# One whole fp32 score product for a head's narrow tile, squares turned behind sums, and norms and masks dealt out anew, in an attention and mixture-of-experts layer

**Profiler page.** How to read it: one execution, slowest core, us unless ns; L and a number is a source line. 1 busy time by engine, 2 the same in 40 slices (tenths; PEclk the granted TensorE clock), 3 DMA queues, 4 the chain that set the end, 5 groups by cost and what they waited for, 6 DMA issues and landing times.

```text
span 649.7 us, 10204 instructions
## 1 busy us (share of the span) xinstructions
PE 634.4 (98%) x3228; PEld 530.3 (82%) x3228; DVE 511.0 (79%) x986; ACT 429.2 (66%) x526; POOL 91.9 (14%) x118
## 2 busy tenths in 40 slices
PE   8999999999999999999999999999999999999994
PEld 5887888888888888888888667888888888888883
DVE  3558999989999899998999986666666666666675
ACT  6599999899888998989977464333333333333333
POOL 1224212222222212222021310000000000000001
PEclk9999999999999999999999999999999999999998
DMA  7032121101211021110020100111111111111101
GB/s 258 1 98 66 66 66 35 33 6 62 66 34 33 2 66 34 34 34 1 34 84 1 33 10 25 55 48 48 42 47 46 43 48 48 48 48 48 48 26 65
DMA packets 25606, 30.72 MB, mean 47 GB/s; under 512 B 7392, under 2 KB 21856, under 8 KB 25568
## 3 DMA queue, kind: packets, MB, share of 16 engines
q1 hardware_dynamic: 25008, 29.86, 15.2%
q10 hardware_dynamic: 560, 0.39, 0.2%
HBM read 29.13 MB, written 1.12 MB: 47 GB/s over the span
## 4 chain that ended last, share of the span: by engine, by line
PE 89%; DVE 5%; ACT 2%; issue 2%; POOL 1%; DVEq 0%; ACTq 0%; POOLq 0%
PE psum_attn L1399 64%; PE psum_attn L1670 20%; PE psum_attn L1445 4%; DVE res L1056 1%; DVE prob_sum L1009 1%; DVE prob_lo L923 1%; DVE stats L1226 1%; POOL rstd L585 1%; PE psum_attn L1395 1%; ACT capped L678 0%; ACT v_all L811 0%; ACT k_norm L811 0%; DVE key_sum L1036 0%; ACT prob L700 0%; PE psum_attn L1463 0%
## 5 line engine op out<-in xcount | busy, mean ns | idle before, releaser
L858 ACT ACTIVATE capped<-psum_attn,b 128x1024 f32<-128x1024 f32 x44 | 49.1, 1117 | 147.2 <-PE psum_attn L1399 147.2
L1264 DVE TENSOR_TENSOR qT_lo<-prob,qT_hi 128x1024 fp32r<-128x1024 f32 x43 | 52.7, 1226 | 75.7 <-ACT qT_hi L867 75.7
L1399 PE MATMUL psum_attn<-x_hi,wq_hi 128*128 128x512 f32 x244 | 96.0, 393 | 0.3 <-ACT capped L847 0.3
L1399 PE MATMUL psum_attn<-x_hi,wq_lo 128*128 128x512 f32 x244 | 95.4, 391 | 0.0
L1399 PE MATMUL psum_attn<-x_lo,wq_hi 128*128 128x512 f32 x244 | 95.4, 391 | 0.0
L700 ACT ACTIVATE prob<-capped 128x1024 f32<-128x1024 f32 (+1 forms) x80 | 77.8, 972 | 10.0 <-DVE prob_sum L1009 2.8
L678 ACT ACTIVATE capped<-psum_attn 128x1024 f32<-128x1024 f32 (+1 forms) x80 | 75.1, 939 | 7.9 <-PE psum_attn L1399 7.1
L1670 PE MATMUL psum_attn<-qT_hi,wq_hi 128*128 128x512 f32 x184 | 72.9, 396 | 0.6 <-DVE qT_lo L923 0.6
L1670 PE MATMUL psum_attn<-qT_lo,wq_hi 128*128 128x512 f32 x184 | 72.7, 395 | 0.0
L1670 PE MATMUL psum_attn<-qT_hi,wq_lo 128*128 128x512 f32 x184 | 72.5, 394 | 0.0
L923 DVE TENSOR_TENSOR prob_lo<-prob,prob_hi 128x1024 fp32r<-128x1024 f32 (+1 forms) x59 | 67.8, 1149 | 4.3 <-ACT prob_hi L710 4.2
(11 more groups left out here) (170 smaller groups left out, 1374.6 us busy)
## 6 DMA issues: line engine op xcount, KB each, us to landing
wq_raw<-in_w SPq DMA_DIRECT2D x92, 128.0 KB, 2.0
rinv_all<-rinv SPq DMA_DIRECT2D x16, 512.0 KB, 4.0
wq_raw<-in_wq SPq DMA_DIRECT2D x4, 512.0 KB, 5.0
wo_raw<-in_wo SPq DMA_DIRECT2D x4, 512.0 KB, 4.4
prob_sum<-in_xT SPq DMA_DIRECT2D x2, 512.0 KB, 4.5
res<-in_x SPq DMA_DIRECT2D x1, 1024.0 KB, 10.0
oT_lo<-rinv SPq DMA_DIRECT2D x2, 512.0 KB, 3.8
capped<-in_wkv SPq DMA_DIRECT2D x1, 512.0 KB, 6.6
```

The lines of the kernel that those rows point to most:

```text
L858: nc.scalar.activation(hidden[:, s, :], slot[s], ACT.Relu, bias=bias).then_inc(relu_done.sem, 1)
L1264: nc.vector.tensor_tensor(h_lo[:, s, :], gated[:, s, :], f32(h_hi[:, s, :]), ALU.subtract).then_inc(h_split.sem, 1)
L1399: mm = nc.tensor.matmul(out, stationary, moving, start=first and j == 0, stop=final and j == len(passes) - 1, skip_group_check=True)
```

**Timings so far.**

- median of 3 runs: 650.81 us (650.78 to 651.34)
- the profiled execution: 651.51 us, span 649.7 us
- TensorE busy (PE): 634.4 us, 98%
- VectorE busy (DVE): 511.0 us, 79%
- ScalarE busy (ACT): 429.2 us, 66%
- GpSimd busy (POOL): 91.9 us, 14%
- granted TensorE clock: 0.997 of full speed
- chain that ended last: PE 89%, DVE 5%, ACT 2%, issue 2%, POOL 1%

**Task.**

```python
q = _rmsnorm((x @ wq.T).reshape(b, t, H, HD).transpose(0, 2, 1, 3), q_gamma)
k = _rmsnorm((x @ wk.T).reshape(b, t, KVH, HD).transpose(0, 2, 1, 3), k_gamma)
v = (x @ wv.T).reshape(b, t, KVH, HD).transpose(0, 2, 1, 3)
k, v = jnp.repeat(k, G, axis=1), jnp.repeat(v, G, axis=1)
attn = jnp.einsum('bhtd,bhsd->bhts', q, k) * SCALE
attn = CAP * jnp.tanh(attn / CAP)
attn = jax.nn.softmax(jnp.where(causal, -jnp.inf, attn), axis=-1)
out = jnp.einsum('bhts,bhsd->bhtd', attn, v).transpose(0, 2, 1, 3).reshape(b, t, H * HD) @ wo.T
x = _layernorm(x + out)
# shared experts, then routed ones with gates from the top 6 of softmax(x @ router_w + router_b)
x = _layernorm(x + (shared_out + routed_out))
```

**Change tried.** In heads 1 to 15 the score tile of 128 by 128 in the first step is one whole fp32 product of `k_norm` and `q_norm`, in place of three passes; VectorE waits for these scores before it writes the next `q_norm`. For heads 2 to 13 the first half of the squares (of the head two ahead) is turned behind the key sums in `late` of step 1, no longer in `early`, and summed by VectorE in step 2. The last head's masks move from VectorE to GpSimd. The split of the first expert weights moves to the last step or two of head 14 and the first step of head 15. Of the first layer norm, tiles 2 and 3 move from ScalarE to VectorE. TensorE's first, discarded products read zeros that VectorE writes, and are nine in place of seven on the identity that GpSimd makes.

```diff
--- before.py
+++ after.py
@@ -167,7 +167,9 @@
 NSTEPS = NWHOLE + NROUTED
 FIRST, LAST = NWHOLE + 2, NSTEPS - 2
 ROUNDS = (LAST - FIRST) // 2
-NORM_ACT = (6, 6)
+
+NORM_ACT = ((0, 1, 4, 5), (0, 1, 2, 3, 4, 5))
+NORM_DVE = tuple(tuple(i for i in range(NT) if i not in tiles) for tiles in NORM_ACT)
 assert FIRST % 2 == 0 and (LAST - FIRST) % 2 == 0
 
 MIXED, WHOLE = 0, (1, 2)
...
...
@@ -526,13 +527,9 @@
         def _(pool):
             nc.gpsimd.memset(minus_half[:], -0.5).then_inc(consts.sem, 1)
             nc.gpsimd.memset(ident[:], 0.0).then_inc(consts.sem, 1)
-            nc.gpsimd.memset(causal[:], 0.0).then_inc(consts.sem, 1)
-            pool.wait_ge(consts.sem, consts.at(2))
+            pool.wait_ge(consts.sem, consts.at(1))
             nc.gpsimd.affine_select(out=ident[:], in_=ident[:], compare_op=ALU.not_equal, fill=1.0, base=0,
                                     pattern=[[-1, P]], channel_multiplier=1).then_inc(consts.sem, 1)
-
-            nc.gpsimd.affine_select(out=causal[:], in_=causal[:], compare_op=ALU.is_ge, fill=MASKED, base=0,
-                                    pattern=[[0, 2], [1, P]], channel_multiplier=-1).then_inc(mask_made.sem, 1)
             def inverse_root(t):
                 pool.wait_ge(q_var_done.sem, q_var_done.at(t))
                 if 1 <= t <= SPREAD:
@@ -552,28 +549,41 @@
                                                    pattern=[[0, blocks], [1, P]], channel_multiplier=-1)
                 last.then_inc(masked.sem, 1)
 
+            def mixed_lo_part():
+                pool.wait_ge(mixed_hi_done.sem, mixed_hi_done.at(0))
+                nc.gpsimd.tensor_tensor(mixed_lo, mixed_raw, f32(mixed_hi), ALU.subtract).then_inc(mixed_split.sem, 1)
+
+            def w1_lo_part(step):
+                pool.wait_ge(w1_hi_done.sem, w1_hi_done.value(0, step))
+                nc.gpsimd.tensor_tensor(w1_lo[:, step], w1_raw[:, step], f32(w1_hi[:, step]),
+                                        ALU.subtract).then_inc(w1_split.sem, 1)
+
+            def w2_lo_part(step):
+                pool.wait_ge(w2_hi_done.sem, w2_hi_done.value(0, step))
+                nc.gpsimd.tensor_tensor(w2_lo[:, step], w2_raw[:, step], f32(w2_hi[:, step]),
+                                        ALU.subtract).then_inc(w2_split.sem, 1)
+
             for t in range(len(FRONT) - 1):
                 inverse_root(t)
             mask(0)
             inverse_root(len(FRONT) - 1)
-            for n in range(STEPS - NSTEP):
+            for n in range(STEPS):
                 h, i = divmod(n, NSTEP)
-                if n + 2 < STEPS - NSTEP and masks_of(n + 2):
+                if n + 2 < STEPS and masks_of(n + 2):
                     mask(n + 2)
+
+                if h == H - 2 and i == 3:
+                    mixed_lo_part()
+                if h == H - 2 and i == 4:
+                    for step in range(NWHOLE):
+                        w1_lo_part(step)
+                if h == H - 1 and i == 0:
+                    for step in range(NWHOLE):
+                        w2_lo_part(step)
                 if i == 2 and h + 2 < H:
                     inverse_root(nth(h + 2))
 
 
-            pool.wait_ge(mixed_hi_done.sem, mixed_hi_done.at(0))
-            nc.gpsimd.tensor_tensor(mixed_lo, mixed_raw, f32(mixed_hi), ALU.subtract).then_inc(mixed_split.sem, 1)
-            for step in range(NWHOLE):
-                pool.wait_ge(w1_hi_done.sem, w1_hi_done.value(0, step))
-                nc.gpsimd.tensor_tensor(w1_lo[:, step], w1_raw[:, step], f32(w1_hi[:, step]),
-                                        ALU.subtract).then_inc(w1_split.sem, 1)
-            for step in range(NWHOLE):
-                pool.wait_ge(w2_hi_done.sem, w2_hi_done.value(0, step))
-                nc.gpsimd.tensor_tensor(w2_lo[:, step], w2_raw[:, step], f32(w2_hi[:, step]),
-                                        ALU.subtract).then_inc(w2_split.sem, 1)
 
             pool.wait_ge(q_turned.sem, q_turned.at(NB * nth(H - 1) + 1))
             nc.gpsimd.memset(logits[:, :, NE:], PADDING).then_inc(padded.sem, 1)
@@ -681,10 +691,8 @@
             def exp(n):
                 w = width_of(n)
                 act.wait_ge(tanh_done.sem, tanh_done.at(n))
-                if masks_of(n) and n < STEPS - NSTEP:
+                if masks_of(n):
                     act.wait_ge(masked.sem, masked.at(mask_event(n)))
-                elif masks_of(n):
-                    act.wait_ge(last_masked.sem, last_masked.at(mask_event(n) - mask_event(STEPS - NSTEP)))
                 if n < 2:
 
                     act.wait_ge(q_turned.sem, q_turned.at(NB * (4 - n) + 1))
@@ -786,12 +794,12 @@
                     q_hi(h + 1, 0)
                 if i == 1 and 2 <= h + 1 < H:
                     q_hi(h + 1, 1)
-                if h == H - 1 and i == 0:
+                if h == H - 2 and i == 3:
                     mixed_hi_part()
-                if h == H - 1 and i == 1:
+                if h == H - 2 and i == 4:
                     for step in range(NWHOLE):
                         w1_hi_part(step)
-                if h == H - 1 and i == 2:
+                if h == H - 1 and i == 0:
                     for step in range(NWHOLE):
                         w2_hi_part(step)
                 if g + 1 < KVH and hg == 0 and i in (2, 3):
@@ -805,7 +813,7 @@
 
 
             def normalise(k, b, to):
-                tiles = range(b * HALF, min((b + 1) * HALF, NORM_ACT[k]))
+                tiles = [i for i in NORM_ACT[k] if i // HALF == b]
                 act.wait_ge(norm_shift_done.sem, norm_shift_done.value(k, b))
                 for i in tiles:
                     nc.scalar.activation(to[:, i, :], norm_in[k][:, i, :], ACT.Identity, bias=norm_shift[:, k, i:i + 1],
...
@@ -945,6 +953,9 @@
                 dve.wait_ge(q_copied.sem, q_copied.at(NB * t + b))
                 if j >= 1:
                     dve.wait_ge(q_split.sem, q_split.at(NB * (j - 1) + b))
+                if j >= 2 and b == 0:
+
+                    dve.wait_ge(scored.sem, scored.at(NSTEP * (j - 1)))
                 to = k_norm[:, j + KVH, cols] if j < 0 else q_norm[:, b, :]
                 nc.vector.tensor_tensor(to, raw_of(t)[:, cols], rinv_of(t, b), ALU.mult).then_inc(q_normed.sem, 1)
 
@@ -981,14 +992,6 @@
             def wo_lo_part(g):
                 dve.wait_ge(wo_hi_done.sem, wo_hi_done.at(g))
                 lo(wo_lo[:], wo_raw[:], wo_hi[:]).then_inc(wo_split.sem, 1)
-
-            def mask(n):
-                dve.wait_ge(tanh_done.sem, tanh_done.at(n))
-                for first, blocks, stride in masks_of(n):
-                    part = capped[:, n % 3, first:first + blocks * stride].rearrange(
-                        "p (b c) -> p b c", b=blocks)[:, :, 0:P]
-                    last = nc.vector.tensor_tensor(part, part, causal[:, 0:blocks, :], ALU.add)
-                last.then_inc(last_masked.sem, 1)
 
             def prob_lo_part(n):
                 w, m = width_of(n), parted(n)
@@ -1078,6 +1081,8 @@
                     square_sum(t, b, o_ps[b])
                 variance(t)
 
+
+            nc.vector.memset(q_square[:, 0:P], 0.0).then_inc(zeroed.sem, 1)
             for b in range(NB):
                 x_lo_part(b)
             for c in range(DC):
@@ -1140,7 +1145,7 @@
                         wo_lo_part(g)
                     if g + 1 < KVH and hg == 2:
                         k_lo(g + 1, 1)
-                    if h + 2 < H:
+                    if h < 2:
                         square_sum(nth(h + 2), 0, early_ps)
                     if h == 0:
                         norm_both(-2)
@@ -1149,6 +1154,8 @@
                 if i == 2:
                     if h >= 1:
                         sum_keys(h - 1, 1)
+                    if 2 <= h < H - 2:
+                        square_sum(nth(h + 2), 0, early_ps)
                     add(n, 0)
                     if h >= 1:
                         inverse_sum(h - 1, 1)
@@ -1162,9 +1169,6 @@
                     if g + 1 < KVH and hg == 1:
                         wq_lo_part(g + 1, 0)
                 if i == 3:
-                    if h == H - 2:
-                        dve.wait_ge(mask_made.sem, mask_made.at(0))
-                        mask(n + 2)
                     if h >= 1:
                         residual(h - 1, 1, 0)
                         residual(h - 1, 0, 0)
@@ -1206,10 +1208,8 @@
             add(n - 1)
             o_lo(NB * (H - 2) + 1)
             add(n)
-            mask(n + 3)
             residual(H - 2, 0, 0)
             add(n + 1)
-            mask(n + 4)
             residual(H - 2, 0, 1)
             sum_keys(H - 2, 1)
             inverse_sum(H - 2, 1)
@@ -1233,10 +1233,12 @@
                 nc.vector.tensor_scalar(minus_mean[:, k, tiles], mean_var[:, k, tiles, 0], -1.0, None,
                                         ALU.mult).then_inc(norm_minus.sem, 1)
 
-            def normalise(k, to):
-
-                dve.wait_ge(norm_rstd.sem, norm_rstd.value(k, 1))
```

(55 more changed lines are left out.)

**Forecast.** The prediction took TensorE's own queue to bound the heads (busy 98% of the span, 89% of the chain of waits). Its terms, -1.6 + 0.4 - 1.0 - 0.3 - 0.3 = -2.8 us, gave 648.0 us, range 646.3 to 649.9 us.

**After the run.** New time over old: 1.0013, so close to no change.

The changed kernel took 651.87 us (median of 20 runs, 651.24 to 652.71) where the kernel before took 650.89 us (20 runs, 650.29 to 651.81). The ratio is 1.0013, with an interval of 1.0007 to 1.0019: 0.8 us slower (the plain difference of the medians is 1.0 us). The profiled execution took 651.39 us (span 649.6 us), 0.5 us under its kernel's median; that of before was 0.6 us over its own, so the two spans are equal and don't show the difference by themselves. They have to be compared stretch by stretch.

The account below looks back on a forecast made before the run.

Parts of the forecast that it names:

- the term for the moved squares: Heads 2 to 13: TensorE waits 0.1 us or so before the weighing in some heads; 0.4 us lost in all.
- The way to a slower kernel that the forecast named: Middle heads: VectorE and ScalarE late for the earlier weighing, 12 heads lose 0.4 us each; 652.4 us, chance of slower 0.06.
- The whole fp32 product: Narrow score tile in the heads: 0.51 us becomes 0.40 us, 0.11 us cheaper; 15 of them give 1.6 us.
- The first norm: TensorE turns the first norm's eight tiles back to back in 0.9 us; 1.0 us back, nothing in the second norm.
- The last head: In the last head, masks off VectorE and weights split earlier may give 0.3 us.
- The earlier discarded products: At the kernel's start, the earlier warm-up may give 0.3 us before the first products.

**Why the prediction was wrong: the sum of squares left the place where VectorE had time for it.**

Forecast were 648.0 us and a gain clear of noise; the measured ratio was 1.0013 (1.0007 to 1.0019), 0.8 us slower.

**The main cause.** The change turns the first half of a head's squares behind the key sums, and with that VectorE sums them behind the key sum. TensorE can't turn the second half until that sum is done. With turn and sum put back and all else of the change kept, the kernel took 649.21 us, 3.2 us less than the changed kernel by the ratios, and the stretch of 12 heads in which they lie shrank from 246.22 to 242.68 us. With only TensorE's turn put back, VectorE's sum still late, it took 651.71 us and the heads 245.80 us. So with the turn early, 3.12 of the 3.54 us in these heads hang on where VectorE sums (the turn late and the sum early was not run).

**How it costs that.** In the traces each engine works through its own list in the program's order. In head 5, where VectorE also splits weights and has no rest, the sum used to stand in front of the low part of q (qT_lo) and the key sum and ended 0.73 us before TensorE asked for it (158.18 and 158.91 us). Now it stands behind both and ends at 158.54 us; TensorE's turn, due at 158.06 us, starts at 158.59 us. And since only 0.4 us of VectorE's work is left between its first and second sum, VectorE in turn sits idle for 0.33 us until the turn is done: a loop between the two engines that the old order had kept loose. The head takes 21.08 us instead of 20.68 us. In a lighter head, such as head 8, the old place was one where VectorE waits for ScalarE anyway. VectorE in head 8, changed kernel and then with the squares put back:

```profile
218.44 0.79 DVE L931 TENSOR_TENSOR qT_lo<-q_norm,qT_hi 128x512 fp32r<-128x512 f32 x1 [1.00 <-ACT qT_hi L628]
219.15 0.68 DVE L1039 TENSOR_REDUCE key_sum<-psum_attn 128x4 f32<-128x512 f32 x1
219.75 0.68 DVE L937 TENSOR_REDUCE q_sum<-psum_attn 128x4 f32<-128x512 f32 x1
```

```profile
216.81 0.68 DVE L937 TENSOR_REDUCE q_sum<-psum_attn 128x4 f32<-128x512 f32 x1
217.92 0.78 DVE L931 TENSOR_TENSOR qT_lo<-q_norm,qT_hi 128x512 fp32r<-128x512 f32 x1 [0.42 <-ACT qT_hi L628]
218.63 0.68 DVE L1039 TENSOR_REDUCE key_sum<-psum_attn 128x4 f32<-128x512 f32 x1
```

The wait for qT_hi is 1.00 us in the first and 0.42 us in the second: the sum (216.81 us) had filled the rest of it for nothing. Behind the wait it delays TensorE by some 0.1 us, and the head takes 20.53 us, although its product is 0.11 us cheaper than before, when it took 20.52 us.

**The step that failed** is the term for the moved squares, +0.4 us. The forecast counted the later turn as nothing in itself and let TensorE wait only in front of the weighing of step 1 (the products of the probabilities with v), for the low part of the probabilities, 0.1 us or so in such heads. It had no term for VectorE's sum, which moves with the turn, nor for the second turn, which waits for it. Measured were 3.5 us over the 12 heads with the rest of the change in place, and 2.3 us for the move alone on the kernel before (ratio 1.0035, 1.0022 to 1.0048; 2.5 us in the 12 heads).

The waits stand in two places. In front of the weighing they come to 1.8 us in the changed kernel: from a head's last scores to the second pass of the weighing, heads 4, 8, 12 and 13 take 1.77 us, head 5 takes 1.88 us, heads 3, 7 and 11 take 2.15 to 2.17 us, and all 12 take 23.06 us. So in head 5, the one that the forecast had read, the wait was the 0.1 us expected; heads 3, 7 and 11 had four times that. In front of the second turn they come to 1.7 us: from the second pass of the scores before it to the turn, the 12 heads take 16.21 us, against 14.52 us with turn and sum put back. With the turn alone put back the first wait went, as the turn fills its place, and the second grew to 2.7 us (17.23 us): most of the lateness of VectorE only showed at another place.

The way to a slower kernel that the forecast named, twelve heads losing 0.4 us each because engines are late for a weighing that comes sooner, had the right heads and half of the mechanism; the missing half is the sum. That its 652.4 us lies near the measured time is in part luck: the loss was 3.5 us and not 4.8 us, and the gains some 2.4 us and not 3.2 us.

**The whole fp32 product, -1.6 us**, was right in the price of the tile: 0.51 us became 0.40 us, and alone on the kernel before it took 1.52 us out of the 12 heads and 1.0 us off the time (0.3 to 1.6). The Trainium skill, in "TensorE: Matmul & The Clock Gate", section "LDWEIGHTS (loading the stationary operand)", has the time of a load of weights go by its number of columns, divided by 1.2, in ns: an estimate of 107 ns for 128 columns. This trace agrees: in the kernel before, narrow records start 0.11 us apart (158.11 and 158.22 us), and taking one of three loads away gave 0.11 us. But where TensorE waits for the sum of squares right behind these very scores, cheaper scores only lengthen the wait. With the squares late the product took 0.6 us out of the heads (246.82 to 246.22 us), and the changed kernel with the tile back in three passes stood at 1.0012 of before, beside 1.0013 with the product.

**The first norm, -1.0 us**, with two of its tiles given to VectorE, brought 0.1 us. The turning of its eight tiles did get shorter, but took 369.03 to 370.41 us = 1.4 us and not 0.9 us, where it had been 369.05 to 371.21 us; the next product starts 0.8 us earlier. Then the two tiles cost VectorE 0.64 us (368.54 to 369.18 us) ahead of the sums, the residual and x_lo (the low part of the turned result) that the next products need, x_lo starts at 372.08 us where it was 371.46 us, and TensorE waits 0.54 us for it. Behind that the kernel before already waited for other engines, 0.61 us for a low part from VectorE and 0.21 us for the second half of the norm, so time gained earlier can end as a longer wait there too. The second turn starts 11.45 us after the first, where it was 11.57 us. No run gives the two tiles back to ScalarE; this is read from the two traces.

**The last head, -0.3 us**, gave 0.83 us between head 14's last scores and the first turn of the norm, 0.1 us of it the product. A wait for the residual that the kernel before had there is gone:

```profile
357.92 0.39 PE L1399 MATMUL psum_attn<-wo_hi,oT_hi 128*128 128x256 f32 x1 [0.85 <-DVE res L1056]
```

The stretch is 32.00 to 32.11 us in the four profiles that have this part of the change and 32.76 to 32.89 us in the four that haven't. Masks and splits were not tried apart, so which of them gave it is open.

**The earlier discarded products, -0.3 us**: alone they measured 0.9995 (0.9986 to 1.0004), so the size stays open. They begin at 1.06 us in place of 1.83 us, but the first product that counts, of k, starts at 5.00 to 5.22 us in all eight profiles, with the old products and with the new; where the trace shows it waiting, it waits for a DMA. From the variant of the changed kernel with only the turn put back:

```profile
5.22 3.67 PE L1403 MATMUL psum_attn<-prob_sum,k_norm 128*128 128x512 f32 x8 [0.38 <-DMA k_norm<-in_wk]
```

From there to the first product of q the profiles differed by up to 1.2 us with the same code.

**The sum.** Move +3.5 us with the product in place, product -1.5 us, last head without its product and norm -0.8 us make +1.2 us; measured were +0.8 us (0.5 to 1.2). The 1.25 us that the profile pair shows at the start are left out, for the reason just given.

**What to carry to other kernels.**

On an engine that is nearly full (in the kernel before, VectorE was busy for 273.65 of the 290 us from 60 to 350 us), the place of an operation in the list is a cost of its own: before moving a product on TensorE, look at where its consumer then stands on the other engine, what stands in front of it, and which of TensorE's next operations waits for that consumer. When a wait goes by one edit, look where it comes back: put back the producer and the consumer one at a time, and compare the length of the whole loop, not the wait. And a cheaper operation pays only where the engine doesn't wait right behind it; here the same edit gave 1.5 us or 0.6 us by the order of something else.

**What the runs showed that I had not expected.**

- A page of the profile with TensorE 98% busy and 634.4 us in both kernels hid some 3.5 us of waits in 12 heads. The share of the chain (89% to 74%), the waits of PEld and the starts of the matmuls showed them.
- The start differs between executions of unchanged code. In some profiles the loads of the k product start 0.85 us apart for a while and then 0.43 us apart, in others 0.43 us apart almost from the beginning. The first product of q began at 8.61, 9.49 and 9.83 us in three profiles with the old discarded products, at 8.56 to 8.73 us in four that start as the change does (the changed kernel and its three variants), and at 9.58 us in one with the new discarded products alone. The granted clock reads 1.00 of full speed from 0 to 10 us in all eight, so the rows show the level of 2.4 GHz there and not that of 1.2 GHz. The Trainium skill, in "TensorE: Matmul & The Clock Gate", section "What's actually happening", says that the number of slow matmuls at a kernel's start varies from run to run; the spread agrees with that, but the cause is not shown here.
- In two profiles a late landing of the norm's factors made VectorE wait 0.91 and 0.86 us in head 1, about as much as the whole product gives on eight tiles (0.11 us each).
